# Causal attention loop: the sum and context matmuls run three key blocks behind the score matmul instead of one, with eight probability tiles instead of four

**Profile.** One profiled execution on the slowest core, in us unless ns is written; L12 is line 12 of the kernel. 1 busy time (PEld: TensorE's weight loads), 2 busy tenths in 40 slices (PEclk: granted clock), 3 DMA queues, 4 the chain that ended last, 5 costly groups with the idle time before them and its releaser, 6 DMA issues.

```text
span 10548.7 us, 91761 instructions; the slowest of 8 cores (10460.7 to 10548.7 us)
## 1 busy us (share of the span) xinstructions
PE 6217.2 (59%) x23698; PEld 2313.9 (22%) x23698; DVE 4121.1 (39%) x4825; ACT 2386.2 (23%) x4166; POOL 1349.1 (13%) x779
## 2 busy tenths in 40 slices
PE   0008587597655556565463078788877827272736
PEld 0003233242111111111121033333333313131312
DVE  3423233113222222222135367777777550505050
ACT  5441011000444444444444100000000010201010
POOL 0002122000000000000000233333333200000000
PEclk9998688687767777777776589999999958585858
DMA  3242421321121121212198644344434223233323
GB/s 111 97 128 48 73 49 41 77 64 54 37 72 59 49 71 38 71 40 69 55 267 288 182 127 127 123 126 128 126 124 125 94 86 136 92 131 99 135 94 126
DMA packets 634848, 1065.18 MB, mean 101 GB/s; under 512 B 339186, under 2 KB 421106, under 8 KB 570610
## 3 DMA queue, kind: packets, MB, share of 16 engines
q1 hardware_dynamic: 429924, 471.99, 16.1%
q10 hardware_dynamic: 168192, 352.40, 9.5%
q0 software_dynamic: 36240, 234.93, 7.5%
HBM read 824.29 MB, written 218.10 MB: 99 GB/s over the span
## 4 chain that ended last, share of the span: by engine, by line
PE 34%; DVE 25%; ACT 13%; DMA 9%; issue 8%; POOL 4%; SPq 3%; ACTq 2%; DVEq 1%; another core or an unknown queue 1%; POOLq 0%
PE pb L68 27%; DVE p_cu L68 5%; PE p2S L68 3%; ACT p_E L68 3%; DVE p_hqt L68 3%; SPq L68 3%; DMA wa_t<-wdT 3%; POOL p_wdtb L68 3%; ACTq L68 2%; DVE p_pm L68 2%; DVE p_wf L68 2%; ACT wa_dump L68 2%; DVE p_invr L68 2%; ACT p_dump L68 2%; DMA wa_t<-wuT 2%
## 5 line engine op out<-in xcount | busy, mean ns | idle before, releaser
L68 PE MATMUL pb<-p_wgt,p_xiT 128*128 128x512 bf16 x4096 | 1083.0, 425 | 604.9 <-DVE p_ht L68 419.6
L68 PE MATMUL pb<-p_wds,p_hTg 128*128 128x512 bf16 x4096 | 921.0, 389 | 272.9 <-DMA p_wds<-wdtd 272.9
L68 ACT ACTIVATE p_E<-pb,p_negB 128x512 bf16<-128x512 f32 x1280 | 879.4, 687 | 773.0 <-PE pb L68 624.2
L68 PE MATMUL p2S<-p_E,g_ones_colb 128*1 128x512 bf16 x1280 | 532.5, 416 | 507.8 <-DVE p_E L68 279.4
L68 DVE TENSOR_TENSOR p_E<-p_E,p_masks 128x512 bf16<-128x512 bf16 x512 | 217.7, 425 | 1479.2 <-ACT p_E L68 1478.7
L68 DVE TENSOR_TENSOR p_cu<-g_sxinv,p4a_swn 128x1 f32<-128x1 f32 x256 | 742.1, 2899 | 28.1 <-DVE p_cg L68 1.8
L68 PEld LDWEIGHTS pb<-p_wgt,p_xiT 128*128 128x128 bf16 x4096 | 428.3, 107 | 1241.3 <-issue 883.3
L68 PE MATMUL pb<-k_pp_xT,k_pp_W 128*128 128x512 bf16 x2048 | 549.2, 432 | 218.5 <-ACT k_pp_qb L68 114.0
L68 ACT ACTIVATE p_sg<-pb,p_cg 128x512 f32<-128x512 f32 x256 | 175.9, 687 | 2182.2 <-DVE p_cu L68 1290.7
L68 PE MATMUL pb<-v_pp_W,v_pp_xT 128*128 128x512 bf16 x2048 | 538.1, 437 | 102.3 <-DMA v_pp_xT<-xlnkv 102.3
L68 PEld LDWEIGHTS pb<-p_wds,p_hTg 128*128 128x128 bf16 x4096 | 407.9, 100 | 785.2 <-issue 325.4
(11 more groups left out here) (162 smaller groups left out, 6866.4 us busy)
## 6 DMA issues: line engine op xcount, KB each, us to landing
p_wds<-wdtd ACTq DMA_DIRECT2D x128, 1024.0 KB, 4.9
wa_t<-wgT POOLq DMA_DIRECT2D x64, 1024.0 KB, 6.1
wa_t<-wuT POOLq DMA_DIRECT2D x64, 1024.0 KB, 6.9
wa_t<-wdT POOLq DMA_DIRECT2D x64, 1024.0 KB, 8.4
p_wf<-wdT SPq DMA_DIRECT2D x64, 1024.0 KB, 6.5
p_wf<-wgT SPq DMA_DIRECT2D x64, 1024.0 KB, 6.3
p_wf<-wuT SPq DMA_DIRECT2D x64, 1024.0 KB, 5.4
hfpd<-p_ht ACTq DMA_DIRECT2D x256, 256.0 KB, 3.1
```

Of the source, the lines that this page charges most:

```text
L68: real = getattr(eng, meth)(*a, **k)
```

**Starting point.**

| What | Value |
|---|---|
| Median of 2 runs | 10505.55 us (10455.06 to 10556.04) |
| Profiled execution, its own time | 10550.25 us |
| Span of the slowest core in it (core 3) | 10548.7 us |
| First and last exponential of attention start at | 2601.8 and 5223.7 us |
| Exponentials, 128x512 each | 1280, of 687 ns (median) |
| Mask products among their blocks, 128x512 each | 512, of 425 ns (median) |
| Granted TensorE clock, head 1, windows 0 to 3 | 0.74, 0.77, 0.82, 0.89 |
| TensorE busy in those windows | 9.63 of 14, 19.14 of 30, 26.42 of 39, 32.53 of 47 us |
| Granted clock in the 61 us just before them, TensorE busy 16.48 us | 0.50 |

**Computes.**

```python
scores = jnp.einsum('bhqd,bhkd->bhqk', q, k) / jnp.sqrt(jnp.float32(D_HEAD))
causal = jnp.tril(jnp.ones((s, s), dtype=bool))
scores = jnp.where(causal[None, None], scores, NEG_INF)
attn = jax.nn.softmax(scores, axis=-1)
out = jnp.einsum('bhqk,bhkd->bhqd', attn, v)
```

**Change tried.** The `E` tiles go from 4 to 8, and `drain` of block kb-3 instead of kb-1 now follows the score matmul of block kb. After the last block of a window up to three blocks are left and are drained one after another. The number and sizes of the instructions stay the same, and the scores still have three PSUM banks (`SCB = [0, 1, 4]`).

```diff
-        Eb = [sb2(f"p2_E{i}", [128, 512], BF16) for i in range(4)]
+        NEB = 8
+        Eb = [sb2(f"p2_E{i}", [128, 512], BF16) for i in range(NEB)]
...
-        Erel = [(sS, 0)] * 4
+        Erel = [(sS, 0)] * NEB
...
-                eb = pkb % 4
+                eb = pkb % NEB
...
-            pend = None
+            pending2 = []
...
                     qk_tok = sT.v
-                    if pend is not None:
-                        drain(pend, pend[0] == 0)
-                        pend = None
-                    eb = kb % 4
+                    while len(pending2) >= 3:
+                        p_ = pending2.pop(0)
+                        drain(p_, p_[0] == 0)
+                    eb = kb % NEB
...
-                    pend = (kb, t, etok)
-                drain(pend, pend[0] == 0)
-                pend = None
+                    pending2.append((kb, t, etok))
+                while pending2:
+                    p_ = pending2.pop(0)
+                    drain(p_, p_[0] == 0)
```

**Outcome.** The kernel now needs 4.1% less time.

The changed kernel takes 10035.27 us (median of 11 runs, 10028.59 to 10140.79) against 10462.18 us (median of 10 runs of the kernel before beside it, 10451.40 to 10561.52). The ratio is 0.9593 (95% interval 0.9553 to 0.9633): 4.1% faster. Executions of one and the same kernel lie up to about 1% apart, so every later run is judged by its ratio to the kernel before that ran beside it. The profiled execution took 10123.01 us; its slowest core, again core 3, has a span of 10121.5 us, 427.2 us shorter than in the profile of before.

The account below looks back on a forecast made before the run. The TensorE-ScalarE loop bounded attention before, ScalarE after; 102 less 78 us gives 24 us a head, 390 us for 16 heads, trimmed to 375, so 10130 us, range 10010 to 10290 us.

Parts of the forecast that it names:

- the price of a block before the change: Attention loop before: 92 us for 72 blocks after window ends, 1.28 us each, used for 80 blocks, 102 us.
- The forecast for after, 78 us a head: Attention after: four windows cost 80 x 0.82 + 12 = 78 us, with about 3 us added per window.
- a trim of 15 us: Attention gain lowered from 390 to 375 us for the mask's own pace and some waits that stay.
- Both waits that the prediction named: In attention, exponentials wait 624 us for scores, row-sum matmuls 279 us for masked tiles; both should nearly vanish.
- ScalarE would set the pace: Attention loop after: exponentials back to back take 0.78 us a block with the gap; 0.82 us taken.
- The way to end slower: TensorE falls to the low clock, three matmuls need 1.28 us a block; some 110 us more, 10615 us; slower 0.02.
- the step on the clock: TensorE in attention: denser matmuls should not lower the granted clock, 0.50 where lightly busy, 0.77 to 0.89 where busiest.

**Why the prediction was right, and where it was off.**

The main cause of the 4.1% is the place of the drain in TensorE's queue. Before, the row-sum matmul of a block stood right behind the next block's scores and waited for that block's exponential and mask: 486.5 us in attention on the profiled core, and the scores behind it waited along. Of these, 173.5 us were the first row sums of the 64 windows and 313.0 us the others. With the drain three blocks behind, the tile is ready when TensorE gets there: the 313.0 us are 2.0 us now, and of the wait at the starts 129.9 us are left, as a wait of the fourth score matmul. The four windows of a head take 80.6 us instead of 105.8 on that core, and 16 heads give 403.7 of the 427.2 us between the two profiled spans. Some 355 of these are the waits just named; the rest was not traced piece by piece. With the eight tiles and the old order the time did not move (ratio 0.9985).

The Trainium skill, page "TensorE: Matmul & The Clock Gate", section "The mechanism", says that matmuls start and end strictly in program order. The traces agree: before, on the profiled core, none of the 1280 score matmuls of attention started ahead of a row sum that stood before it in the queue, however long that waited.

**The forecast.** 10130 us were predicted, with a range of 10010 to 10290, and 10035.27 us measured: the direction and the mechanism held, and the gain was 427 us instead of 375.

**The size of the gain.** The step that was off is the price of a block before the change. It was taken from a head's second to fourth window, 1.28 us a block, and used for all 80 blocks: 102 us a head. The first window was not among them. Its eight blocks are all masked, run at a lower clock and carry the start and the end of a whole window: it took 14.23 us, 1.78 us a block. The four windows measured 105.8 us. The forecast for after, 78 us a head, was too low as well: 80.6 us on the profiled core and 78.9 us on core 7. On the profiled core most of the one error covers the other (25.2 us a head instead of 24; 404 us in the windows against a forecast of 390), which is luck in part. The rest of the 52 us is a trim of 15 us for a slow mask and for waits that stay, of which little showed, since the waits for masked tiles fell to 2.0 us, and 23 us outside the windows: 10 between heads, and an attention that starts 17 us earlier with 5 us more behind it. The change touches nothing ahead of attention, and in the profile before the cores start it up to 99 us apart, so these 17 us can't be credited to the change.

**Diagonal and the rest.** Both waits that the prediction named were real and separate. With the lag of three on the diagonal alone the kernel gained 2.2% (ratio 0.9784), with it off the diagonal alone 1.1% (0.9895). The diagonal has 40% of the blocks and more than half of the gain, since there the mask product comes after the exponential: before, blocks came about 1.4 us apart on it and 1.06 us off it, and now 0.85 us on both at the full clock. The prediction had put no price of its own on the start of a window before the change. On the profiled core a window needed 6.0 us from its first exponential to its fifth, when the third score matmul stood behind the first row sum, and now needs 3.4 us. These starts give 164 of the 404 us, the later blocks on the diagonal 172 and those off it 66.

**The pace afterwards.** The prediction said that ScalarE would set the pace at 0.82 us a block. The size was nearly right (0.845 us at the full clock), the engine was wrong. With exponentials cut to half their columns, 0.47 instead of 0.69 us long, the blocks stayed 0.845 us apart and the time was about the same (ratio to before 0.9582 against 0.9593). TensorE's three matmuls are the pace: they start 0.22, 0.31 and 0.31 us after one another, a sum that the prediction had not formed for the full clock. In the changed kernel the trace's wait list named the previous exponential as releaser (598 times); a list that names the last finisher is no proof of who holds the pace.

**The clock.** The way to end slower was that TensorE would fall to the low clock, and the prediction held that denser matmuls do not lower the granted clock. It did not fall so, and in the first windows the clock rose: before, nine of the 16 first windows had a granted clock of 0.50, the lower level, all the way through; after, none was below 0.60. The stretches of one such window on the profiled core, before and then after (stretch, us, busy us with counts of TensorE, its weight loads, VectorE, ScalarE and GpSimd, granted clock, DMA share, GB/s):

```profile
2769.95:2784.87 14.92, 11.52 (x23) 1.62 (x22) 3.40 (x8) 5.50 (x8) 0.00 (x0) 0.50 0.15 63
```

```profile
2724.48:2735.02 10.54, 9.62 (x23) 1.64 (x21) 3.41 (x8) 5.50 (x8) 0.00 (x0) 0.64 0.10 42
```

TensorE is busy for 77% of the window before and 91% after, and the clock rises before the window ends. With the lag of three on the diagonal alone no first window was below 0.60 either (core 2); with it off the diagonal alone seven of 16 stayed at 0.50 (core 0). So part of the first window's gain is clock, given by the same removed wait. It is the smaller part: at a granted clock of 0.66 one first window took 13.86 us before and one took 10.69 after, which is 3.2 us of the mean gain of 4.1.

In the second to fourth windows the granted clock was lower after: 0.82, 0.86 and 0.89 on the profiled core, where it had been 0.88, 0.90 and 0.94. The time at 0.50 in these 48 windows hardly changed (256 us before, 262 after), but it is a larger share of shorter windows. And 146 us at 0.81 came in, a level that no core showed in its windows before; after, cores 0 to 3 have it and cores 4 to 7 not. There the step on the clock did not hold. That the denser matmuls brought it is not shown: with the eight tiles and the old order two cores had it in their windows too, for over 100 us each.

**The lag needed.** A row sum could start 1.58 us after the start of its score matmul off the diagonal and about 2.26 us on it. At 0.845 us a block, a lag of one leaves 1.15 us, a lag of two 2.00 and a lag of three 2.84. A lag of two with the old four tiles took the ratio to 0.9645, and its row sums still waited 31 us for masked tiles inside the windows.

**What to carry to other kernels.**

When an engine works in order and its queue has producer and consumer of another engine's result close together, count the time from the producer's start to the result's readiness, divide it by the pace that the loop should reach, round up, and put the consumer that many blocks later; the longest chain (here the masked one, 2.26 us against 0.845 us a block, so three) sets the number. Price the blocks of each kind and each window apart before adding up, and ask of the forecast pace which engine holds it by summing the distances between starts on each engine, not by busy time.

**What the runs showed that was not expected.**

**Three matmuls cost 0.845 us, not three times the shortest distance.** At the full clock the score matmul starts 0.22 us after the context matmul, but the row sum and the context matmul each start 0.31 us after the one ahead. The timeline of the changed kernel, core 7, in a stretch at the full clock (start, us, instruction; PEld is the weight load):

```profile
3416.26 0.08 PEld L68 LDWEIGHTS p2S<-p_E,g_ones_colb 128*1 128x1 bf16 x1 [0.42 <-issue]
3416.26 0.38 PE L68 MATMUL p2S<-p_E,g_ones_colb 128*1 128x512 bf16 x1
3416.56 0.10 PEld L68 LDWEIGHTS pb<-p_E,p_v 128*128 128x128 bf16 x1 [0.23 <-issue]
3416.57 0.39 PE L68 MATMUL pb<-p_E,p_v 128*128 128x512 bf16 x1
3416.58 0.10 PEld L68 LDWEIGHTS pb<-p_qT,p_kT 128*128 128x128 bf16 x1
...
3416.79 0.38 PE L68 MATMUL pb<-p_qT,p_kT 128*128 128x512 bf16 x1
```

The score's weight load lies far ahead of its matmul (3416.58 to 3416.79), while the two other loads start with their own matmuls, 0.08 and 0.10 us long, about the 0.09 us of difference. That the load is the reason was not tested. The page "TensorE: Matmul & The Clock Gate" of the Trainium skill, section "Back-to-back issue gap", gives about 216 ns for 512 columns at the full clock as the gap of an isolated matmul, and 131 ns as measured in a sustained stream. The first distance, 0.22 us, agrees with the 216 ns, the two others don't, and none comes near the 131 ns.

**TensorE's clock can stand between its levels in a dense stretch.** Two dense stretches of 16 us in fourth windows of different heads, after, core 3 (columns as above):

```profile
2948.00:2964.00 16.00, 16.00 (x58) 3.65 (x57) 1.70 (x4) 12.99 (x20) 0.00 (x0) 1.00 0.00 1
3517.00:3533.00 16.00, 16.00 (x49) 3.14 (x48) 0.45 (x2) 10.99 (x16) 0.00 (x0) 0.81 0.00 0
```

In the second one blocks came 0.99 us apart instead of 0.845, while the exponential kept its 0.69 us, and that window took 34.18 us instead of 29.56:

```profile
3520.21 0.69 ACT L68 ACTIVATE p_E<-pb,p_negB 128x512 bf16<-128x512 f32 x1 [0.30 <-PE pb L68]
3521.20 0.69 ACT L68 ACTIVATE p_E<-pb,p_negB 128x512 bf16<-128x512 f32 x1 [0.30 <-PE pb L68]
```

This is a second sign that TensorE holds the pace after the change, and such stretches on some cores are a part of why core 3 spent 28 us more in its windows than core 7. The same page of the Trainium skill, section "Seeing it yourself", tells of a peak-current limit that takes the whole die to 13/16 of the full clock, 0.81. The row's 0.81 agrees; no run here shows what set it off.
